# A graph layer's stage with its adjacency products split into two 64-row halves, and its banks, output buffers and order of work rearranged

## The diff under test

- The adjacency product of a tile is made of two products of 64 rows by 64 columns, one graph each, on the upper and the lower half of TensorE's rows. Each graph goes to a bank of its own, so a pair of tiles uses two banks (0 and 1, or 5 and 6) and one ScalarE copy reads both.
- The n3 transposes of both pairs, the logits and the gates use bank 7; the expert products of both pairs use bank 4, each pair after the other has been read.
- The output buffer is doubled (in the space of weights no longer used), with a semaphore for each half.
- TensorE: the transposes of the first pair before the expert products, those of the second behind; the logits between the two halves of the third layer's weight products. VectorE: `finish` of the first pair goes from ahead of `graph_sum` to behind `graph_pick`, and `graph_pick` goes behind the third layer's work on the first pair.

```diff
-        outc = c(GT * D, "p (j n) -> p j n", j=GT)
+        c(GT * D)
+        outc = w_lo[:, 0:2 * GT * D].bitcast(F32).rearrange("p (s j n) -> p s j n", s=2, j=GT)
...
             def store_out(g):
                 sp.wait_ge(out_done, g.n + 1)
-                sp.dma_start(tokens4(out, g.n), outc).then_inc(out_out, 16)
+                sp.dma_start(tokens4(out, g.n), outc[:, g.slot]).then_inc(out_out[g.slot], 16)
...
             def copy_a(g, layer, pair):
                 act.wait_ge(a_mm[layer], 2 * g.n + pair + 1)
-                act.activation(hT[:, 2 * pair:2 * pair + 2].rearrange("p j k n -> p (j k n)"),
-                               bank[pair][:, :], ACT.Copy).then_inc(a_ready[layer], 1)
+                act.activation(hT[:, 2 * pair:2 * pair + 2].rearrange("p j k (b n) -> p b (j k) n", b=2),
+                               bank_a[pair][:, :, 0:2 * KD * NODES].rearrange("p b (a n) -> p b a n", n=NODES), ACT.Copy
+                               ).then_inc(a_ready[layer], 1)
...
                     for j in range(2):
                         for k in range(KD):
-                            mm = pe.matmul(bank[pair][:, (j * KD + k) * P:(j * KD + k + 1) * P],
-                                           src[:, 2 * pair + j, k * P:(k + 1) * P],
-                                           adj_sb[:, g.slot, 2 * pair + j], start=True, stop=True)
+                            for b in range(2):
+                                rows, at = slice(b * NODES, (b + 1) * NODES), (j * KD + k) * NODES
+                                mm = pe.matmul(bank_a[pair][:, b, at:at + NODES],
+                                               src[rows, 2 * pair + j, k * P:(k + 1) * P],
+                                               adj_sb[rows, g.slot, 2 * pair + j, rows], start=True, stop=True)
                     mm.then_inc(a_mm[layer], 1)
...
             def graph_expert(g, pair):
 
                 pe.wait_ge(we_in[g.slot][pair], 16 * GT * (g.used + 1))
                 pe.wait_ge(n3T_ready, 2 * g.n + pair + 1)
-                wait(pe, ysum_done, 2 * (g.n - 1) + pair + 1)
+                wait(pe, ysum_done, 2 * g.n + pair)
...
-                            mm = pe.matmul(bank[6 + pair][rows, j * D:(j + 1) * D],
+                            mm = pe.matmul(bank[4][rows, j * D:(j + 1) * D],
...
                     if cur:
                         times_adj(g, 1)
                         times_w(g, 1)
+                    if prev:
+                        n3_transposes(gp, 0)
                     if prev2:
                         graph_expert(gpp, 0)
                     if prev:
-                        n3_transposes(gp)
+                        n3_transposes(gp, 1)
                     if cur:
                         times_adj(g, 2)
+                        times_w(g, 2, (0,))
                     if prev:
                         graph_logits(gp)
                     if cur:
-                        times_w(g, 2)
+                        times_w(g, 2, (1,))
                     if prev2:
                         graph_expert(gpp, 1)
...
             def finish(g, pair):
                 if pair == 0:
                     dve.wait_ge(beg_in[g.slot], 2 * GT * 16 * (g.used + 1))
-                    wait(dve, out_out, 16 * g.n)
+                    wait(dve, out_out[g.slot], 16 * g.used)
...
                     if nxt:
                         stats_x2(g1)
-                    if prev2:
-                        finish(gpp, 0)
                     if prev:
                         graph_sum(gp)
-                    if prev:
-                        graph_pick(gp)
                     if cur:
                         add_bias(g, 2, (0,))
                         add_x3(g, 0)
                         stats_x3(g, 0)
+                    if prev:
+                        graph_pick(gp)
+                    if prev2:
+                        finish(gpp, 0)
+                    if cur:
                         add_bias(g, 2, (1,))
                         add_x3(g, 1)
                         stats_x3(g, 1)
```

More of the change, by code:

```diff
@@ L279, in program @@
         pick_i = sb("pick_i", [2 * GT, 2], I32)
-        bank = [ctx.enter_context(nc.psum_tensor(f"bank{i}", [P, 512], F32)) for i in range(5)]
+        bank01 = ctx.enter_context(nc.psum_tensor("bank01", [P, 2, 512], F32))
+        bank = [bank01[:, 0], bank01[:, 1]]
+        bank += [ctx.enter_context(nc.psum_tensor(f"bank{i}", [P, 512], F32)) for i in range(2, 5)]
         bank56 = ctx.enter_context(nc.psum_tensor("bank56", [P, 2, 512], F32))
@@ L285, in program @@
         bank.append(ctx.enter_context(nc.psum_tensor("bank7", [P, 512], F32)))
+        bank_a = (bank01, bank56)
         route_bank = (bank[1], bank[1], bank[1], bank[7])
@@ L373, in program @@
         beg_in = [sem(f"beg_in{s}") for s in range(2)]
-        out_out = sem("out_out")
+        out_out = [sem(f"out_out{s}") for s in range(2)]
         half_sum = sem("half_sum")
@@ L594, in _ @@
             straight4(GROUPS + 1, GROUPS + 2, stage_c(False, False, False, True))
-            sp.wait_ge(out_out, 16 * GROUPS)
+            for s in range(2):
+                sp.wait_ge(out_out[s], 16 * GROUPS // 2)
             for s in range(2):
@@ L950, in copy_n3T @@
                 act.activation(n3T[:, g.slot, 2 * pair:2 * pair + 2].rearrange("p j k n -> p (j k n)"),
-                               bank[4 + pair][:, :], ACT.Copy).then_inc(n3T_ready, 1)
+                               bank[7][:, :], ACT.Copy).then_inc(n3T_ready, 1)
             def exp_lg(g):
@@ L1203, in times_w, with n3_transposes @@
                     mm.then_inc(b_mm[layer], 1)
[L1205 to L1215, removed]
+            def n3_transposes(g, pair):
+                pe.wait_ge(n3_done, GT * g.n + 2 * pair + 2)
+                wait(pe, n3T_ready, 2 * g.n + pair)
+                if pair == 0:
+                    wait(pe, gate_taken, g.n)
+                for j in range(2):
+                    for k in range(KD):
+                        mm = pe.transpose(bank[7][:, (j * KD + k) * P:(j * KD + k + 1) * P],
+                                          n3[:, 2 * pair + j, k * P:(k + 1) * P], ident)
+                mm.then_inc(n3T_mm, 1)
             def graph_logits(g):
@@ L1219, in graph_logits @@
                 for k in range(KD):
-                    mm = pe.matmul(bank[4][0:2 * GT, 0:E1], m_T[:, k].rearrange("p j g -> p (j g)"), wg1_sb[:, k],
+                    mm = pe.matmul(bank[7][0:2 * GT, 0:E1], m_T[:, k].rearrange("p j g -> p (j g)"), wg1_sb[:, k],
                                    start=(k == 0), stop=(k == KD - 1))
@@ L1226, in spread_gate @@
                 pe.wait_ge(spread_done, g.n + 1)
-                pe.matmul(bank[4][:, E1:E1 + GT], const_of("half_of", 2 * GT),
+                pe.matmul(bank[7][:, E1:E1 + GT], const_of("half_of", 2 * GT),
                           spread[:, :], start=True, stop=True).then_inc(spread_mm, 1)
@@ L1789, in graph_pick @@
                 dve.wait_ge(lg_mm, g.n + 1)
-                link(g, dve.scalar_tensor_tensor(out=lg[:, :], in0=bank[4][0:2 * GT, 0:E1], scalar=1.0 / NODES,
+                link(g, dve.scalar_tensor_tensor(out=lg[:, :], in0=bank[7][0:2 * GT, 0:E1], scalar=1.0 / NODES,
                                                  in1=bg1_sb[:, :], op0=ALU.mult, op1=ALU.add))
@@ L1813, in take_gate @@
                 wait(dve, out_done, g.n - 1)
-                dve.tensor_copy(gate[:, g.slot], bank[4][:, E1:E1 + GT]).then_inc(gate_taken, 1)
+                dve.tensor_copy(gate[:, g.slot], bank[7][:, E1:E1 + GT]).then_inc(gate_taken, 1)
             def finish(g, pair):
@@ L1818, in finish @@
                     dve.wait_ge(beg_in[g.slot], 2 * GT * 16 * (g.used + 1))
-                    wait(dve, out_out, 16 * g.n)
+                    wait(dve, out_out[g.slot], 16 * g.used)
                     dve.wait_ge(gate_taken, g.n + 1)
                 dve.wait_ge(out_mm, 2 * g.n + pair + 1)
-                dve.tensor_tensor(outc[:, 2 * pair:2 * pair + 2].rearrange("p j n -> p (j n)"),
-                                  bank[6 + pair][:, :],
+                dve.tensor_tensor(outc[:, g.slot, 2 * pair:2 * pair + 2].rearrange("p j n -> p (j n)"),
+                                  bank[4][:, :],
                                   beg[g.slot][:, 2 * pair:2 * pair + 2].rearrange("p j n -> p (j n)"),
@@ L1827, in finish @@
                 for j in (2 * pair, 2 * pair + 1):
-                    ins = dve.scalar_tensor_tensor(out=outc[:, j], in0=outc[:, j],
+                    ins = dve.scalar_tensor_tensor(out=outc[:, g.slot, j], in0=outc[:, g.slot, j],
                                                    scalar=gate[:, g.slot, j:j + 1], in1=x23[:, g.x_slot, j],
```

## The computation

```python
def _gcn_layer(x, adj, W, b):
    support = jnp.einsum('bnf,fh->bnh', x, W)
    return jnp.einsum('bnm,bmh->bnh', adj, support) + b

def _L1_ffn_ref(x, Wg, bg, We, be):
    scores = jax.nn.softmax(jnp.mean(x, axis=1) @ Wg + bg, axis=-1)
    idx = jnp.argmax(scores, axis=-1)
    gate = jnp.take_along_axis(scores, idx[:, None], axis=-1)
    W_sel = We[idx]
    b_sel = be[idx]
    y = jnp.einsum('bsd,bdo->bso', x, W_sel) + b_sel[:, None, :]
    return gate[:, :, None] * y
...
x = x + _L1_gnn_ref(_layernorm(x, axis=-1), adj, W1, b1, W2, b2, W3, b3)   # relu after layers 1 and 2
x = x + _L1_ffn_ref(_layernorm(x, axis=-1), Wg, bg, We, be)
```

## Baseline

| what | value |
| --- | --- |
| time, median of 3 runs | 1418.16 us (1415.74 to 1419.37) |
| the profiled execution's own time | 1423.24 us |
| its span | 1421.6 us |
| granted TensorE clock, mean | 0.948 |
| TensorE busy | 1257.3 us (88%) |
| VectorE busy | 798.4 us (56%) |
| stage C | from about 1001 us to the end |
| round 2 of stage C (first adjacency product to that of round 3) | 1020.56 to 1052.20 |
| 12 rounds after it | 1052.20 to 1352.73, 25.04 us each; the shortest 22.64 us |

### One profiled run, no edit

How to read it: one execution, slowest core, us unless ns; L and a number is a source line. 1 busy time by engine, 2 the same in 40 slices (tenths; PEclk the granted TensorE clock), 3 DMA queues, 4 the chain that set the end, 5 groups by cost and what they waited for, 6 DMA issues and landing times.

```text
span 1421.6 us, 28447 instructions
## 1 busy us (share of the span) xinstructions
PE 1257.3 (88%) x7190; PEld 1020.0 (72%) x7191; DVE 798.4 (56%) x2186; ACT 529.5 (37%) x1084; POOL 568.5 (40%) x712
## 2 busy tenths in 40 slices
PE   7989986897899949999999999994988988989883
PEld 4546554786788838888888888884767867767761
DVE  2687877477544423444444444443756767777752
ACT  4646554441223212323322322321534453535430
POOL 3545686554463675123302320006443543535110
PEclk9999998898999978999999999997989999999996
DMA  9656664554465647334424431114366666757554
GB/s 300 179 172 211 194 206 154 175 172 145 148 196 179 188 154 227 98 104 140 123 85 131 144 100 52 55 49 122 113 167 183 201 194 188 210 174 197 145 154 128
DMA packets 172357, 222.33 MB, mean 156 GB/s; under 512 B 34177, under 2 KB 131201, under 8 KB 172289
## 3 DMA queue, kind: packets, MB, share of 16 engines
q1 hardware_dynamic: 133632, 129.29, 30.4%
q0 software_dynamic: 38656, 92.30, 21.3%
HBM read 159.00 MB, written 62.52 MB: 156 GB/s over the span
## 4 chain that ended last, share of the span: by engine, by line
PE 35%; SPq 10%; DMA 6%; issue 5%; DVE 5%; POOL 1%; ACT 0%; DVEq 0%; POOLq 0%
PE bank L1111 25%; SPq L571 4%; DMA out<-work 4%; PE bank L1201 4%; SPq L566 3%; SPq L567 3%; PE bank L1135 3%; PE bank L1187 1%; PE bank L1103 1%; DVE m_T L1776 1%; POOL work L752 1%; DVE work L1822 1%; DVE work L1828 1%; DMA work<-in_be 0%; PE bank L1239 0%
## 5 line engine op out<-in xcount | busy, mean ns | idle before, releaser
L879 ACT ACTIVATE hsT_hi<-bank 128x512 fp32r<-128x512 f32 x135 | 80.7, 598 | 376.1 <-PE bank L1135 376.1
L1671 DVE TENSOR_TENSOR work<-bank,work 128x512 f32<-128x512 f32 x135 | 93.3, 691 | 178.6 <-PE bank L1111 89.3
L1201 PE MATMUL bank<-gw_sb,work 128*128 128x256 f32 x768 | 188.5, 402 | 0.0
L1111 PE MATMUL bank<-w_hi,xsT_hi 128*128 x540 | 182.4, 419 | 0.0
L1111 PE MATMUL bank<-w_lo,xsT_hi 128*128 x540 | 171.4, 399 | 0.0
L1111 PE MATMUL bank<-w_hi,xsT_lo 128*128 x540 | 168.3, 393 | 0.0
L1201 PEld LDWEIGHTS bank<-gw_sb,work 128*128 128x128 f32 x768 | 150.8, 202 | 21.8 <-ACT work L937 0.2
L664 POOL DMA_DIRECT2D w_hi<-in_w x48 | 35.6, 758 | 296.9 <-PE bank L1111 295.0
L752 POOL DMA_INDIRECT work<-ys_dram,slot_now x128 | 125.8, 983 | 49.4 <-issue 36.0
L640 POOL DMA_INDIRECT xs_dram<-xg,slot_now x128 | 126.2, 986 | 38.4 <-issue 32.8
L1664 DVE TENSOR_TENSOR hsT_lo<-bank,hsT_hi 128x512 fp32r<-128x512 f32 x135 | 93.4, 692 | 77.1 <-ACT hsT_hi L879 76.2
(11 more groups left out here) (187 smaller groups left out, 2247.9 us busy)
## 6 DMA issues: line engine op xcount, KB each, us to landing
work<-in_we SPq DMA_DIRECT2D x128, 256.0 KB, 2.9
work<-in_w POOLq DMA_DIRECT2D x48, 512.0 KB, 4.6
w_hi<-in_w POOLq DMA_DIRECT2D x48, 512.0 KB, 5.7
work<-xs_dram SPq DMA_DIRECT2D x135, 128.0 KB, 2.0
ys_dram<-work SPq DMA_DIRECT2D x135, 128.0 KB, 1.7
work<-in_x SPq DMA_DIRECT2D x16, 512.0 KB, 5.5
x_dram<-work SPq DMA_DIRECT2D x16, 512.0 KB, 3.0
n_dram<-work SPq DMA_DIRECT2D x16, 512.0 KB, 3.6
```

The source lines that it names most:

```text
L879: act.activation(hsT_hi[:, i.slot], bank[0][:, :], ACT.Copy).then_inc(hsT_hi_ready, 1)
L1111: mm = pe.matmul(to, a[:, k * P:(k + 1) * P], w[:, ds(w_columns + k * n, n)], start=(a is hi and w is w_hi and k == 0), stop=(a is lo and ...
L1201: mm = pe.matmul(bank[2 + pair][:, j * D:(j + 1) * D], hT[:, 2 * pair + j, k], gw_sb[:, layer, k], start=(k == 0), stop=(k == KD - 1))
L1671: dve.tensor_tensor(h_sb[:, i.slot], bank[4 + i.slot][:, :], g_sb[:, i.slot], ALU.mult).then_inc(h_done, 1)
```

## Measured

The kernel now needs 2.8% more time.

The changed kernel takes 1456.49 us (1454.32 to 1459.23), the kernel before, beside it, 1416.95 us (1415.33 to 1419.37): a ratio of 1.0279, 95% interval 1.0253 to 1.0304. The forecast of 1415 us missed, and its range to 1446 us as well. The profiled executions have spans of 1452.6 and 1421.6 us, 31.0 us apart. The medians are 39.5 us apart: the profiled execution before took 1423.24 us, longer than its median, and the one of the changed kernel 1454.32 us, its shortest. So the traces explain 31.0 us of the loss, and 8.5 us lie between executions.

The account below looks back on a forecast made before the run. Stage C was taken as bound by TensorE, unbroken except ahead of the logits. 13 rounds cost about +2 us, round 2 saves some 5, the tail 1 to 2: about 1414 us, stated as 1415, range 1388 to 1446.

Parts of the forecast that it names:

- The removal of the old wait: Stage C, TensorE ahead of the logits: most of its 44.8 us of waiting for VectorE's graph sum goes away.
- round 2: Stage C, 31.6 us before: saves some 5 us because its long wait for the first biases is hidden.
- The tail: End of the kernel: saves 1 to 2 us, since the last group's statistics now come later.
- the sum: Whole kernel: the rounds' cost less the savings of round 2 and the tail, about 1414 us.
- The new wait: TensorE ahead of the second pair's expert products, until finish has read shared bank 4: 2.9 us a round.
- the term for the rounds: Stage C: 13 rounds, each 24.9 us against 25.04 us before, cost about +2 us with the adjacency's possible extra.
- The fall of the clock: TensorE in the new wait: a falling clock would also end the kernel near 1450 us; no chance of its own.
- The adjacency's direct price: Adjacency layers, 32 half-size instructions at 92 ns, 1.5 us in parallel halves: no net change, perhaps 0.1 us more a layer.
- The rival named in the forecast: Adjacency: the halves' weight loads don't overlap, 1 us more a layer, 3 us a round, kernel near 1450 us; no own chance.

## Looking back

### Why the prediction was wrong

- The main cause of the slowdown: TensorE's old wait ahead of the logits, 2.2 us a round and of very unequal length, was exchanged for one of 2.9 us in every round, for the bank that both pairs of expert products now share, and behind it TensorE's clock falls to its lower level, more so with half-row adjacency products. Of the 2.5 us that a round grew, the longer wait is 0.7 us, the clock 1.2 us and the half-row products directly 0.5 us; 0.1 us is rounding and work. With VectorE's finish called earlier, so that the bank is free in time, the changed kernel took 1422.9 us instead of 1456.5. With the wait kept and the adjacency put back to whole products it took 1428.9 us. With both it took 1410.6 us, 0.4% less than before. The two don't add: half rows cost 27.6 us beside the wait, and 12.3 us without it. Moving finish gave no clean removal of waiting: TensorE then waited for the relu, up to 2.6 us at a time, and a round still took 25.0 us.

- The removal of the old wait was forecast, and is right: of the 44.8 us at the logits 1.9 us are left, and round 2 became 4.2 us shorter where 5 was said. The tail saved 0.3 us, not 1 to 2. Rounds 0 and 1, which the sum left out, grew by 5.0 us; with whole products put back alone they took 20.1 and 19.8 us, 0.7 us more than before, so 4.3 us of it came with the half rows, most of it at the low clock.

- The new wait was forecast at 2.9 us a round from the lengths of VectorE's steps, and measured 2.91 us (32.0 us in 11 rounds). A round at full clock with whole products and the wait filled took 25.0 us, with half rows 25.5 us; the forecast had 24.9 us.

- The step that failed is the term for the rounds, 13 of them at a cost of about 2 us in all; 12 of them cost 30.1 us. It set a new round of 24.9 us, put together from steps at full clock, against the mean round before of 25.04 us, which held 0.8 us of low clock (25.04 less 2.2 us of wait and 22.0 us of work, which is the shortest round of 22.64 us less its wait). No term of the sum had a price for the new round's clock, though every round was to have a wait of 2.9 us. In the kernel before, seven of eight waits of up to 2.3 us had left the clock alone, and all four of 3.6 to 4.1 us had pulled it down, so it was in doubt. The fall of the clock was named only as another way to the slower side, with no chance of its own, and the 1450 us given there lay outside the stated range. Filling the wait with products that nobody reads shows its price: 1430.3 us instead of 1456.5, a round of 25.5 us instead of 27.6.

- The adjacency's direct price was forecast as none or 0.1 us a layer, from 92 ns an instruction; 64 columns over all rows took 113 ns. It was 0.5 us a round for three layers, 0.17 us a layer (25.54 against 25.02 us with the wait filled): 2.00 us against 1.95 us for the layer itself, the rest at its ends. It was small. What was missed is its second effect: with the same wait of 2.9 us, half rows had a clock of 0.92 and whole rows 0.96, and a round was 1.55 us longer, three times the direct price.

- The rival named in the forecast, that the loads of the halves don't overlap and cost 1 us a layer, is not what happened: 32 products of 64 columns took 1.93 us over half the rows and 3.62 us over all of them. The Trainium skill has both halves of this: different tiles of the array can load weights and multiply at the same time (TensorEngine Tiling (Array Packing), Key Properties), and loading weights takes time by their columns, not their rows (TensorE: Matmul & The Clock Gate, LDWEIGHTS). The traces agree: every adjacency product here has 128 weight columns, and 64 moving columns over all rows still took 113 ns, where the page's formula gives an estimate of 107 ns for the load alone.

A budget of the round (us, from the means above):

| term | before | changed |
| --- | --- | --- |
| work at full clock, whole products | 22.0 | 22.1 |
| half-row products, directly | 0 | 0.5 |
| wait | 2.2 | 2.9 |
| low clock | 0.8 | 2.0 |
| round | 25.0 | 27.5 |

The terms are differences between rounds of these kernels, so they add up by their making. The work of 22.1 us is the 25.02 us of the kernel with whole products and the wait filled, less the 2.9 us of the wait's place; 0.5 us is what half rows added to it, and 2.0 us what filling the wait took off. The granted clock agrees: the 8% that it lacks in the changed kernel's rounds are 2.2 us of 27.5, the 3% before are 0.8 us of 25.0.

That the half-row products bring the low clock more easily is measured twice: behind waits of 2.8 to 3.1 us it fell in 12 of 13 cases with half rows and in 7 of 12 with whole ones, and with finish called early, behind waits of 1.4 to 2.6 us, in 6 of 7 and in 3 of 11. By which of their properties is not settled. Nor was the moment of a wait varied by itself, which may count too, since waits of one length in one kernel did both. Short products (64 moving columns) over all rows kept the clock at 0.97 in the rounds, which points to the rows; but from the start of stage C, behind some 17 us of idleness, they left it low for 6.9 us of work, and half-row ones for 3.6 us, where whole products had it up by then or shortly after, which points to the short instructions.

### What to carry to other kernels

Price the clock with each wait: one that comes in every round can cost more than its own length, here 2.0 us on top of 2.9. The longest waits behind which the trace shows full clock, and the shortest behind which it shows the low level, say how much in doubt a new wait is. Take the low clock out of the old mean before comparing it with a round put together from steps at full speed. When two pairs share one buffer, the reader's place in its engine's order sets the wait, and moving that reader gives back only what the reader's engine has to spare. Splitting a product by rows halves its columns and doubles its loads; where weights are loaded for each product anyway, as here, nothing is won.

### What was not expected of the hardware

- A float32 product of 128 weight columns takes 113 ns an instruction with 64 moving columns and 118 ns with 128 (16 in 1.89 us, from 1052.20 us to the next product in the kernel before). Halving the moving columns is worth 4%.
- Two such products on the two halves of the rows overlap almost wholly: 60 ns each instead of 113.
- The same wait of 2.87 us left the clock up in one round and pulled it down in another of the same kernel; with half rows 12 of 13 such waits did, with whole rows 7 of 12. In two rounds of the changed kernel the low level lasted on through the adjacency layer and into the weight products (clock 0.83 and 0.85).
- From the start of stage C, behind some 17 us of idleness, the clock rose at about the end of the first adjacency layer with whole products, and only well into the weight products behind it with half-row ones (3.62 against 5.48 us for the same 16 instructions).
- More work was faster: six unread products a round made the changed kernel 26 us quicker.
